# Pick products after the turned maxima: a new order of operations in each turn on three engines of a graph layer

### What is the reference?

```python
msg_in = concatenate([h[src], h[dst], w[:, None]], axis=1)
msg = relu(msg_in @ W1 + b1) @ W2 + b2
agg = segment_max(msg, dst, num_segments=n)      # 0 for a node without edges
upd_in = concatenate([h, agg], axis=1)
x = layernorm(x + relu(upd_in @ U1 + c1) @ U2 + c2)
```

### What was edited?

The three lists are reordered, and some lags shift by one turn. Nothing else changes: the same instructions run on the same data.

On TensorE the edge's `pick_rows` goes from the head of turn t+1 (lag 2) to turn t (lag 1), between `turn_maxima` and `update_1`; `update_2` goes behind `pick_ends`; `turn_sums` goes from ahead of `update_1` to behind it, at the end of the turn. On ScalarE and VectorE the stages follow in the new order, with the normalisation's stages one turn later (lag 11 for 10, statistics and moments at lag 10) and `update_hidden` one turn earlier.

```diff
-                pipeline(act, [(9, update_hidden), (10, deviation), (2, dst_columns), (3, messages), (10, normalise_first), (8, agg_columns),
-                               (7, split_ewindow), (2, hidden), (1, src_columns), (3, message_rows), (10, normalise_last), (0, split_window),
-                               (3, store)], at={})
+                pipeline(act, [(11, deviation), (3, messages), (7, split_ewindow), (8, agg_columns), (11, normalise_first), (11, normalise_last),
+                               (2, hidden), (1, src_columns), (3, message_rows), (0, split_window), (3, store), (1, dst_columns),
+                               (8, update_hidden)], at={})
...
-                pipeline(dve, [(10, moments), (1, pick_columns), (10, factors), (1, window_rest), (10, shifts), (9, residual), (3, node_column),
-                               (7, end_nodes), (3, run_maximum), (7, pick_ends), (2, hidden_rest), (1, src_rest), (9, statistics)],
+                pipeline(dve, [(1, pick_columns), (11, factors), (1, window_rest), (11, shifts), (3, run_maximum), (7, end_nodes), (9, residual),
+                               (3, node_column), (7, pick_ends), (2, hidden_rest), (1, src_rest), (10, statistics), (10, moments)],
                          at={3: find_starts, 5: keep_starts})
...
-                pipeline(pe, [(2, pick_rows), (9, update_2), (3, layer_2), (8, pick_ends), (2, layer_1), (1, turn_rows), (3, turn_maxima),
-                              (9, turn_sums), (8, update_1)], at={4: turn_starts})
+                pipeline(pe, [(3, layer_2), (8, pick_ends), (9, update_2), (2, layer_1), (1, turn_rows), (3, turn_maxima), (1, pick_rows),
+                              (8, update_1), (9, turn_sums)], at={4: turn_starts})
```

### What does the profiler show before the change?

How to read it: one execution, slowest core, us unless ns; L and a number is a source line. 1 busy time by engine, 2 the same in 40 slices (tenths; PEclk the granted TensorE clock), 3 DMA queues, 4 the chain that set the end, 5 groups by cost and what they waited for, 6 DMA issues and landing times.

```text
span 945.1 us, 21889 instructions
## 1 busy us (share of the span) xinstructions
PE 893.5 (95%) x4759; PEld 706.5 (75%) x4808; DVE 831.5 (88%) x2700; ACT 770.6 (82%) x1577; POOL 558.6 (59%) x503
## 2 busy tenths in 40 slices
PE   0779999999999999999999999999999999999985
PEld 0667878777787787787777877777777777877853
DVE  7778999999999999999999999999999999999864
ACT  1558888888888888888888888888888888888865
POOL 7766665666656666666565665666656566563121
PEclk9989999999999999999999999999999999999998
DMA  8677676777777777767677676776867767776451
GB/s 257 168 215 205 207 233 205 224 227 213 231 208 219 232 210 230 215 212 230 209 231 212 216 239 201 228 222 206 244 201 227 224 212 235 201 229 195 127 183 52
DMA packets 216667, 199.36 MB, mean 211 GB/s; under 512 B 19134, under 2 KB 171898, under 8 KB 216628
## 3 DMA queue, kind: packets, MB, share of 16 engines
q1 hardware_dynamic: 187878, 145.03, 51.5%
q0 software_dynamic: 12624, 25.92, 11.0%
q10 hardware_dynamic: 16126, 28.01, 7.8%
HBM read 145.21 MB, written 53.67 MB: 210 GB/s over the span
## 4 chain that ended last, share of the span: by engine, by line
PE 90%; DVE 3%; ACT 2%; issue 2%; DMA 2%; DVEq 0%; SPq 0%; ACTq 0%
PE hid_ps L937 11%; PE src_ps L946 10%; PE hid_ps L876 8%; PE hid_ps L877 7%; PE hid_ps L878 7%; PE lo_ps L870 7%; PE lo_ps L927 7%; PE hi_ps L927 6%; PE hi_ps L870 6%; PE msg_ps L907 5%; PE src_ps L857 4%; PE row_ps L953 2%; PE small_ps L953 2%; PE msg_ps L877 2%; PE msg_ps L878 2%; PE msg_ps L876 2%
## 5 line engine op out<-in xcount | busy, mean ns | idle before, releaser
L282 POOL DMA_INDIRECT src_rows<-in_x_dram,src_idx x392 | 403.7, 1030 | 109.4 <-issue 98.3
L307 POOL TENSOR_TENSOR ewindow_lo<-ewindow,window_hi 128x640 fp32r<-128x640 f32 x98 | 152.2, 1553 | 261.9 <-DVE epick L745 242.2
L710 DVE TENSOR_TENSOR_SCAN max_T<-restart,max_T,spare_ps 128x512 f32<-128x512 bf16 x97 | 124.2, 1280 | 37.3 <-ACT spare_ps L518 37.1
L692 DVE TENSOR_SCALAR pick<-place,win_row 128x284 fp32r<-128x284 f16 (+4 forms) x490 | 145.3, 363 | 6.4 <-issue 5.3
L870 PE MATMUL hi_ps<-pick,window_hi 128*128 128x284 f32 (+4 forms) x490 | 131.6, 287 | 9.9 <-DVE window_lo L699 9.9
L745 DVE TENSOR_SCALAR epick<-count,ewin_node 128x264 fp32r<-128x264 f16 (+4 forms) x490 | 137.4, 348 | 0.1
L927 PE MATMUL hi_ps<-epick,window_hi 128*128 128x264 f32 (+4 forms) x490 | 131.7, 291 | 0.7 <-ACT dst_lo L506 0.7
L870 PE MATMUL lo_ps<-pick,window_lo 128*128 128x284 f32 (+4 forms) x490 | 129.0, 299 | 0.0
L927 PE MATMUL lo_ps<-epick,ewindow_lo 128*128 128x264 f32 (+4 forms) x490 | 127.4, 293 | 0.0
L937 PE MATMUL hid_ps<-x_T,u1a 128*128 128x512 f32 x196 | 109.6, 641 | 4.3 <-DVE hid_lo L683 1.0
L946 PE MATMUL src_ps<-hid_T,u 128*128 128x512 f32 x196 | 106.7, 626 | 6.1 <-ACT hid_T L551 6.1
(11 more groups left out here) (127 smaller groups left out, 2122.0 us busy)
## 6 DMA issues: line engine op xcount, KB each, us to landing
ewindow<-msg_rows SPq DMA_DIRECT2D x98, 330.0 KB, 3.5
window<-in_x_dram SPq DMA_DIRECT2D x98, 320.0 KB, 3.3
msg_rows<-max_rows ACTq DMA_DIRECT2D x98, 264.0 KB, 4.1
x_T<-in_x_cols_dram SPq DMA_DIRECT2D x98, 256.0 KB, 3.7
out_dram<-out_rows SPq DMA_DIRECT2D x97, 256.0 KB, 4.3
place<-place_rows SPq DMA_DIRECT2D x98, 128.0 KB, 3.4
restart<-restart_rows SPq DMA_DIRECT2D x98, 128.0 KB, 3.5
src_rows<-in_x_dram,src_idx POOLq DMA_INDIRECT x392
```

The costliest lines, as they stand in the source:

```text
L282: pool.indirect_dma_start(out=src_rows[:, slot, q, :], out_offset=None, in_=x[:, :], in_offset=bass.IndirectOffsetOnAxis(ap=src_idx[:, c, ...
L307: pool.tensor_tensor(ewindow_lo[:, two, :, :], ewindow[:, slot, :, 0:D], window_hi[:, 2 + two, :, :].bitcast(F32), ALU.subtract).then_inc( ...
L692: last = dve.tensor_scalar(pick[:, two, at], place[:, slot, first:end], win_row[:, tile:tile + 1], None, ALU.is_equal)
L710: dve.tensor_tensor_scan(max_T[:, two, :], restart[:, slot, :], spare_ps[:, :], max_T[:, 1 - two, CH - 1:CH] if later(c, 1) else RESTART, ...
```

### What were the times without the change?

| | before |
|---|---|
| time, median of 3 runs | 947.09 us (946.45 to 949.12) |
| the profiled execution's own time | 946.96 us |
| its span in the profile | 945.1 us |
| TensorE matmuls (PE), busy | 893.5 us, 95% |
| VectorE (DVE), busy | 831.5 us, 88% |
| ScalarE (ACT), busy | 770.6 us, 82% |
| GpSimd (POOL), busy | 558.6 us, 59% |
| chain that ended last, PE's share | 90% |
| granted TensorE clock, mean | 0.994 of full speed |

### Did it help?

The edit saved 2.6% of the run time.

| | before | after |
|---|---|---|
| median of the runs side by side | 946.77 us (945.38 to 949.12) | 923.39 us (920.03 to 923.79) |
| ratio | | 0.9743, 95% interval 0.9724 to 0.9761 |
| the profiled execution's own time; span | 946.96; 945.1 us | 920.03; 918.1 us |
| PE / DVE / ACT busy | 893.5 / 831.5 / 770.6 us | 869.7 / 847.3 / 782.3 us |
| PE / DVE / ACT busy, share of the span | 95 / 88 / 82% | 95 / 92 / 85% |

The kernel became 2.6% faster. The profiled execution after is the fastest of four. The other three have spans of 921.4 to 921.9 us at a granted TensorE clock of 0.991 where it has 0.995, so the two profiles differ by 27.0 us and the medians by 23.4 us.

A forecast was written before the change was run, and what follows sets the result against it. TensorE, busy 95% of the span, was taken to bound the kernel. From 947 us, 22.6 us of idle time was subtracted, giving 924.5, plus a little for returning waits: 926 us, with 8 chances in 10 for 917 to 942 us.

The forecast's parts named there:

- The loss: TensorE before the node's first layer: waits until VectorE has taken the hidden columns' low part, about 0.30 us a turn.
- What fills it: Edge picks, ten products taking 1.27 us, placed behind the turned maxima; they end after the low part, so the wait goes.
- more time to read out the picks' banks: Before the node picks: the pick banks get more time to be read out; no size given.
- The sum: Whole kernel: 947 less 22.6 us of idle time in 94 turns gives 924.5, plus a little for returning waits: 926 us.
- TensorE's work: TensorE's own work in a turn was claimed to stay the same.
- The floor of a turn: TensorE's turn, read as about 9.2 us, can fall to about 8.9 us.
- Ramp and tail as unchanged: Start and end of the kernel: taken as unchanged, though one more lag may cost a few us.
- The risk: VectorE ending the low part over 0.66 us late each turn brings the wait back in full; slower had chance 0.11.
- The 965 us: Kernel time named for the wait's return before the node layer, with half a microsecond more per turn.

### Why was the prediction right?

**The loss.** The prediction said that TensorE loses about 0.3 us in each turn waiting before the node's first layer, because that layer writes the bank that VectorE is still reading for the low part of the hidden columns. This is the main cause of the measured gain: with the orders untouched, and that part taken for a quarter of the columns so that the bank is free earlier, the kernel took 918.5 us instead of 946.7, and its turn fell from 9.06 to 8.76 us, the turn of the changed kernel (whose tail is 4.6 us longer than this run's). The figure of 0.30 us was right by luck: it was read from one turn, in which the sums took 0.78 us to the next start. In the mean they took 0.69 us, against 0.48 us without the wait; the missing 0.10 us lay in the node layer, which the prediction didn't count.

**What fills it.** It said that the edge picks (`pick_rows`), 1.27 us of TensorE's work (1.36 us in their new place), would cover the wait. After the change they run from 506.78 to 508.14 us while VectorE ends the low part at 507.46, and the idle time before the node layer fell from 22.6 us to 5.0 us over the span. With the sums (`turn_sums`) turned ahead of the node layer again, but the picks still in the gap, the wait stayed away (8.80 us a turn, 928.5 us). The low part itself came no earlier: it starts 0.4 us after the turned maxima in both kernels. The prediction also named, without a price, more time to read out the picks' banks before the node picks (`pick_ends`); the stretch of the node picks fell by 0.03 us only.

**The sum.** 22.6 us were counted from the idle rows; the steady turns gave 26.4 us, 0.30 in place of 0.24 us a turn. The term was a little too small because a late start costs more than the idle time: in the old order the node layer itself took 1.66 us from its first matmul to the next stage with the wait, 1.56 us without it. In the changed kernel, where it stands behind the picks, it takes 1.63 us without any wait, and the sums, with other work behind them, take 0.39 us instead of the 0.48 us of the old order without the wait. So TensorE's work did not stay quite the same, but these changes, under 0.1 us a stretch, cancel. The forecast of 926 us (917 to 942) stands beside 923.4 us. The floor of a turn was put at 8.9 us, from a turn read as 9.2 us; the mean turn was 9.06 us, and 8.76 us was measured.

**Ramp and tail as unchanged.** True of their sum only: the ramp became 4.7 us shorter and the tail 4.1 us longer. In the tail, where only nodes are left, node layers now start 6.37 us apart, before 5.46 us. TensorE stands for 0.20 us a turn until ScalarE has normalised, and for 1.48 us before the node picks. Rows of after, tail:

```profile
885.37 1.42 DVE L745 TENSOR_SCALAR epick<-count,ewin_node 128x264 fp32r<-128x264 f16 x5
...
886.43 0.72 PE L953 MATMUL row_ps<-ident,sum_T 128*128 128x128 f32 x4 [0.20 <-ACT out_rows L560]
...
886.99 1.53 POOL L307 TENSOR_TENSOR ewindow_lo<-ewindow,window_hi 128x640 fp32r<-128x640 f32 x1 [4.84 <-DVE epick L745]
...
888.62 0.36 PE L927 MATMUL hi_ps<-epick,window_hi 128*128 128x264 f32 x1 [1.48 <-issue]
```

The profile names nothing for the longer wait. But the node picks need the low part of the window rows, which GpSimd begins only when VectorE has made the masks, and which ends at 888.52, 0.1 us before they start. With the node picks now ahead of the node's second layer, that chain fits no longer behind other work once the edge stages are gone. This is read from the rows; no run tests it.

**The risk.** The wait was to come back if VectorE ended the low part over 0.66 us late in the shorter turn. It didn't: VectorE, now busy for 92% of the span, left 0.61 to 0.68 us of room in every turn between 110 and 830 us. The 965 us named for that case come out only if the half microsecond is counted from the floor of 8.9 us: 0.2 us above the turn before, in 94 turns, on 947 us.

**What the prediction left out.** It gave the whole gain to the picks, and said nothing of why the other stages had to move. Moving the picks alone made the kernel slower, 1018.7 us: the node's second layer then follows the first at once and waits 0.83 us a turn for the columns that ScalarE makes between them. TensorE's new order without the new lists on ScalarE and VectorE took 1301 us, above all because the statistics of the sums, now turned last, held up ScalarE's copies of the picks, for which the node picks waited 2.2 us a turn. The new lists on ScalarE and VectorE with the old order on TensorE took 1037.7 us. The picks pay for the change; the rest makes room for them. Which of the moves on ScalarE and VectorE are needed for it was not tried one by one.

The Trainium skill, page "Perfetto Trace Analysis", section "Matmuls", advises rotating independent groups of matmuls through different PSUM banks, so that one group's evacuation overlaps the next group's products. This kernel shares one bank between the two first layers; the trace agrees that the evacuation then shows (0.30 us a turn), and that work for other banks put between the two hides it as well.

### What carries over to other kernels?

When a stage writes a bank that another engine is still emptying, count how much of the own engine's work stands between the two uses, and move a block there that is long enough (here 1.36 us against the 0.48 us of the turned sums) and whose inputs are ready by then. Then look at the place that the block leaves: it covered another wait there (0.83 us a turn), and that cover has to be found again, with the lists of the engines that feed and drain the stages moved to match. To price a wait before reordering, shorten the operation that causes it and compare the turns: here the reordering reached the turn without the wait, 8.76 us, and no more.

### What did the runs show of the hardware?

A wait cost more than its idle time. Where `update_1`, the node's first layer, started late, the stretch before it was 0.20 us longer and the stage itself 0.10 us longer (1.66 against 1.56 us, in the old order); where `update_2` waited 0.83 us, the turn was 1.06 us longer than in the run without that wait, though there the lists of ScalarE and VectorE differ too.

The rows of the weight loads show where the 0.10 us went. Loads of the first product of `update_1` before, with the low part shortened, and after:

```profile
509.42 0.30 PEld L937 LDWEIGHTS hid_ps<-x_T,u1a 128*128 128x128 f32 x2 [0.32 <-issue]
...
501.60 0.31 PEld L938 LDWEIGHTS hid_ps<-x_T,u1a 128*128 128x128 f32 x2
...
508.09 0.30 PEld L937 LDWEIGHTS hid_ps<-x_T,u1a 128*128 128x128 f32 x2
```

With the wait, load and product start together (509.42); without it the load runs 0.12 us ahead, behind the product before it (501.60, product 501.72); after the change 0.05 us (508.09, 508.14). The next product starts 0.56, 0.46 and 0.52 us after the first one, so in all three 0.56 to 0.58 us after the load. By these rows, what the late start costs beyond the idle time is the weight load (PEld) that no longer runs ahead.

The idle time before a matmul can sit in the rows of the weight loads: of the 22.6 us before line 937 (that layer's first product), the matmuls' own waits show 1.0 us, for their modelled ends reach over the gap: in one turn before, the row of the turned sums (508.64, 0.65 us long) ends at 509.29, only 0.13 us before the node layer's start at 509.42. The distance between the starts of stages is the safer measure.

Waits of over 2 us a turn went with a lower clock: in the run with 12.9 us a turn, a single one, TensorE's granted clock was 0.902 in the mean, against 0.995 after the change. Of the two levels, 1.2 and 2.4 GHz, that is the lower one for about a fifth of the time. The Trainium skill, page "TensorE: Matmul & The Clock Gate", section "What's actually happening", states that "the default state is throttled, and activity releases the throttle"; the trace agrees, 0.902 beside 0.995.
